# Attention: GpSimd adds the two key halves of the exponentials before TensorE sums them

### Which function is being tuned?

```python
xn = _rms_norm(x, g_norm) * (1.0 + scale) + shift
q, k, v = split(xn @ W_qkv)                       # 16 heads of 32
q = _rms_norm(q, g_q); k = _rms_norm(k, g_k)
logits = jnp.einsum('bhqd,bhkd->bhqk', q, k) * d ** (-0.5)
attn = jax.nn.softmax(logits, axis=-1)
o = jnp.einsum('bhqk,bhkd->bhqd', attn, v)        # -> [b, n, 512]
o = o + o @ W_out
# then x = x + ffn(o), where ffn is:
xq = fake_quant(o, 8, -1)                         # round(x / scale), scale = max|x| / 127 of the row
y = relu(xq @ fake_quant(kernel) + fake_quant(bias))
return fake_quant(y, 8, -1)
```

### What does the change do?

GpSimd adds the two key halves of `pT` for a group of four heads into a new tile `pS` (128 x 4 x 256, f32). `values` takes the product with v as before, waits for `pS`, and forms the sums from it with 4 matmuls in place of 16. The copies of x1 on GpSimd (`keep_x1`) now stand behind the adds of groups 2 and 3. The quantisation writes its intermediate to `zt` in place of `yq`, which is gone; `pS` has its size.

```diff
+        pS = sb("pS", [P, HPC, T])
-        yq = sb("yq", [P, TB, D])
...
-                    for which in range(2):
-                        for kt in range(TB):
-                            for r in range(HPC):
-                                n = m * HPC + r
-                                last = nc.tensor.matmul(A[(m + 1) % 2][DH * r:DH * r + DH, which * T:(which + 1) * T],
-                                                        ones[:, 0:DH] if which else v[:, kt, n * DH:(n + 1) * DH],
-                                                        pT[:, n % (2 * HPC), kt, :],
-                                                        start=(kt == 0), stop=(kt == TB - 1))
+                    for kt in range(TB):
+                        for r in range(HPC):
+                            n = m * HPC + r
+                            nc.tensor.matmul(A[(m + 1) % 2][DH * r:DH * r + DH, 0:T], v[:, kt, n * DH:(n + 1) * DH],
+                                             pT[:, n % (2 * HPC), kt, :], start=(kt == 0), stop=(kt == TB - 1))
+                    pe.wait_ge(pS_ready, b * KC + m + 1)
+                    for r in range(HPC):
+                        last = nc.tensor.matmul(A[(m + 1) % 2][DH * r:DH * r + DH, T:2 * T], ones[:, 0:DH], pS[:, r, :],
+                                                start=True, stop=True)
                     last.then_inc(pv_done, 1)
...
-                    step(nc.vector.tensor_scalar(yq[:, h, :], G[h][:], inv, MAGIC, ALU.mult, ALU.add))
-                    nc.vector.tensor_scalar(qn[:, h, :], yq[:, h, :], MAGIC, None, ALU.subtract).then_inc(q_ready, 1)
+                    step(nc.vector.tensor_scalar(zt[:, h, :], G[h][:], inv, MAGIC, ALU.mult, ALU.add))
+                    nc.vector.tensor_scalar(qn[:, h, :], zt[:, h, :], MAGIC, None, ALU.subtract).then_inc(q_ready, 1)
...
+                def add_halves(b, m):
+                    pool.wait_ge(exp_ready, b * HEADS + (m + 1) * HPC)
+                    if m:
+                        pool.wait_ge(pv_done, b * KC + m)
+                    own = pT[:, (m % 2) * HPC:(m % 2 + 1) * HPC]
+                    nc.gpsimd.tensor_tensor(pS[:], own[:, :, 0, :], own[:, :, 1, :], ALU.add).then_inc(pS_ready, 1)
...
-                    if f is not None:
-                        keep_x1(f)
+                    for m in range(KC):
+                        add_halves(b, m)
+                        if f is not None and m >= 2:
+                            keep_x1(f, m - 2)
```

More of the change, by code:

```diff
@@ L315, in layer0 @@
             sem("x1_ready"), sem("x1T_done"), sem("x1T_ready"), sem("x1_kept"))
-        pool_turn = sem("pool_turn")
+        pool_turn, pS_ready = sem("pool_turn"), sem("pS_ready")
         w_next = sem("w_next")
@@ L680, in scale_x, with keep_x1 @@
                                                 ).then_inc(xr_ready, 1)
[L682 to L685, removed]
+                def keep_x1(f, h):
+                    pool.wait_ge(x1_ready, f * TB + h + 1)
+                    nc.gpsimd.tensor_copy(x[:, f * TB + h, :], x1s[:, h, :]).then_inc(x1_kept, 1)
+                def add_halves(b, m):
[4 more added lines that the diff above has]
+                    nc.gpsimd.tensor_tensor(pS[:], own[:, :, 0, :], own[:, :, 1, :], ALU.add).then_inc(pS_ready, 1)
                 def turn(b, f, last_one=False):
@@ L708, in _ @@
                 turn(B - 1, B - 2, last_one=True)
-                keep_x1(B - 1)
+                for h in range(TB):
+                    keep_x1(B - 1, h)
         assert self.ysteps == YSTEPS, self.ysteps
```

### What did one profiled run look like?

The page is one execution under the profiler, slowest core; times in us unless marked ns, Lnnn a source line. Parts: engine busy times, 40 slices in busy tenths (PEclk is TensorE's granted clock), DMA queues, the critical chain, the costliest instruction groups (busy, mean ns, idle before and its releaser), DMA issues. The chain is left out here.

```text
span 2243.2 us, 99077 instructions
## 1 busy us (share of the span) xinstructions
PE 1960.6 (87%) x42171; PEld 1330.3 (59%) x42194; DVE 1361.6 (61%) x3275; ACT 826.9 (37%) x1694; POOL 768.3 (34%) x987
## 2 busy tenths in 40 slices
PE   3998889888867999999999999988778888888886
PEld 2544444444436777777777777766556566666663
DVE  3355565455665666666666666668756556566663
ACT  1222322232322222222222222225546666566663
POOL 0000000000013333333333333332347767677774
PEclk9799999999978999999999999989989999999998
DMA  6100000000102111111111121232279999999996
GB/s 234 53 1 0 0 0 0 0 0 0 57 14 31 21 26 21 25 22 24 23 24 24 21 26 21 26 87 90 87 193 243 230 244 243 228 235 244 242 240 122
DMA packets 95260, 191.96 MB, mean 86 GB/s; under 512 B 14424, under 2 KB 40448, under 8 KB 95216
## 3 DMA queue, kind: packets, MB, share of 16 engines
q1 hardware_dynamic: 63632, 115.86, 20.2%
q0 software_dynamic: 29184, 72.11, 15.8%
q10 hardware_dynamic: 2400, 3.42, 0.4%
HBM read 127.39 MB, written 43.58 MB: 76 GB/s over the span
## 5 line engine op out<-in xcount | busy, mean ns | idle before, releaser
L838 PE MATMUL bank<-whi,hx 128*8 128x128 bf16 (+1 forms) x20480 | 486.6, 222 | 31.9 <-DVE hx L1017 13.4
L838 PEld LDWEIGHTS bank<-whi,hx 128*8 128x8 bf16 (+1 forms) x20480 | 362.3, 114 | 134.3 <-DVE hx L1017 129.7
L1719 PE MATMUL bank<-xgT,wgu_hi 128*112 128x256 bf16 (+1 forms) x1536 | 269.9, 278 | 69.3 <-DVE xgT L1838 66.2
L838 PE MATMUL bank<-wlo,hx 128*8 128x128 bf16 (+1 forms) x12288 | 309.3, 219 | 1.2 <-issue 1.2
L1678 POOL DMA_INDIRECT out_rows<-y,slot_tok x128 | 225.0, 1758 | 152.2 <-issue 114.1
L1030 POOL COPY xT<-hx 128x32 f32 x256 | 62.2, 243 | 527.2 <-DVE hx L1017 527.2
L821 PE MATMUL bank<-w_in,xc 128*128 (+1 forms) x528 | 229.4, 518 | 0.0
L1719 PEld LDWEIGHTS bank<-xgT,wgu_hi 128*112 128x112 bf16 (+1 forms) x1536 | 176.9, 121 | 84.9 <-issue 78.1
L838 PEld LDWEIGHTS bank<-wlo,hx 128*8 128x8 bf16 (+1 forms) x12288 | 214.6, 95 | 1.5 <-issue 1.5
L926 ACT ACTIVATE dr<-rT 128x32 f32<-128x32 f32 x256 | 67.7, 264 | 394.1 <-DVE rT L1002 394.1
L1719 PE MATMUL bank<-xgT,wgu_lo 128*112 128x256 bf16 (+1 forms) x768 | 212.5, 277 | 0.0
(11 more groups left out here) (274 smaller groups left out, 3716.5 us busy)
## 6 DMA issues: line engine op xcount, KB each, us to landing
wgu<-in_w_gate_up SPq DMA_DIRECT2D x64, 704.0 KB, 5.6
gseed<-parts SPq DMA_DIRECT2D x199, 96.0 KB
wdn<-in_w_down SPq DMA_DIRECT2D x64, 224.0 KB, 3.5
wdn<-in_w_down SPq DMA_DIRECT2D x64, 128.0 KB, 4.7
x<-in_x SPq DMA_DIRECT2D x4, 1024.0 KB, 21.2
hs_rows<-rows SPq DMA_DIRECT2D x16, 256.0 KB, 2.4
out_rows<-x SPq DMA_DIRECT2D x16, 256.0 KB, 2.2
w_in<-in_W_qkv SPq DMA_DIRECT2D x1, 3072.0 KB, 26.2
```

Source lines behind the costliest of these rows:

```text
L838: last = nc.tensor.matmul(into[32 * j:32 * j + rows, 0:P], hk, part[:, k, at:at + P], start=False, stop=(a + 1 == len(passes) and k == KC ...
L1719: last = nc.tensor.matmul(out, wgu_part[s][j][:, k, cols], xgT[:, i, k, :], start=(k == 0 and (i, j) == PARTS[0]), stop=(k == KC - 1 and ( ...
```

### How long did it take before?

| | |
|---|---|
| measured, median of 3 | 2253.15 us |
| the profiled execution | 2245.35 us (span 2243.2 us) |
| PE, DVE, ACT, POOL busy | 87%, 61%, 37%, 34% |
| layer 0, with its set-up | to about 620 us of the span |
| exponentials of heads 0 to 3 end, turn of 372 to 406 us | 380.72 us |
| exponentials of heads 4 to 7 end | 384.61 us |
| exponentials of heads 8 to 11 end | 388.67 us |
| exponential of head 15 ends | 400.63 us |
| POOL, 300 to 400 us | 7.18 us busy |

### What was expected?

VectorE was taken to pace the middle of each attention turn, the last exponential and values(3) its end. 1.1 + 1.6 - 0.5 = 2.2 us a turn, over 7 turns 15 us, gave 2267 us, range 2254 to 2277.

### Did it help?

The kernel now needs 1.9% more time.

The kernel after takes 2298.41 us (median of 4 runs, 2295.51 to 2300.38) against 2253.79 us before (4 runs, 2252.8 to 2257.09): ratio 1.0191, interval 1.0169 to 1.0212, or 44.6 us slower. The forecast was 2267 us, and at most 2277 us. The direction was right, the size was not.

What follows compares the result with a forecast made beforehand.

Steps and rivals of the forecast that it cites:

- 1.1 us behind the first add: Layer 0 attention: qn write at 381.47 waits until 383.3, so second quantised tile and first sums come about 1.1 us late.
- 1.6 us behind the third: Third GpSimd add, behind the exponentials of heads 8 to 11, holds the zt passes for about 1.6 us more.
- That the adds hold VectorE: VectorE passes with two SBUF inputs, and the 128x512 tensor_scalars, wait while a GpSimd add (estimated 2.5 us) runs.
- What the holds cost: Waits of VectorE behind the first and third GpSimd adds: 1.1 and 1.6 us a turn.
- What the shorter sums save: TensorE: 12 of 16 sum matmuls per four heads go, 0.65 us at full clock, 1.3 at low; first and last on path.
- That some 0.5 us come back at the end of a turn: Turn's end: last add ends at 403.2 against sums that finished at 404.3; some 0.5 us come back.
- The strongest way to the other side: Tensor_scalars don't block, adds overlap freely; each turn gains 0.65 + 0.65 us, about 9 us, giving 2244 us; faster 0.13.

### Why was the prediction wrong in size, and right in direction?

The main cause of the 44.6 us (2253.79 to 2298.41 us) is in two parts of like size. A turn of layer 0, of which seven have a feed-forward beside the attention, grew from 71.69 to 78.49 us, by 6.8 us. 3.5 us of that are two VectorE passes that stand still while GpSimd adds: the quantised tile's write (1.98 us instead of 0.43) and the rescaling in the feed-forward (2.44 instead of 0.49). Another 3.4 us are TensorE at half its clock, some 20 us of a turn at the low level instead of 7: 2.1 us in the projection, 1.0 us around the first group's sums, and 0.4 us in the transposes that end a turn (each rounded). Against that stands 0.1 us, by which the last group's sums end sooner. The forecast had 2.2 us a turn: 1.1 us behind the first add, 1.6 us behind the third, and 0.5 us gained at the end. (Seven times 2.2 us on 2253 us is 2268 us; it gave 2267.)

- **That the adds hold VectorE: right.** It was read from a 32-element VectorE add that took 2.99 us beside a GpSimd add in the router. With the adds running but unused by TensorE, both holds were there (1.96 and 1.98 us) and the kernel took 2280.8 us against 2259.7 for the kernel before, about half of the loss. With the passes moved to PSUM, none of the 16 writes of the quantised tile took over 0.693 us, beside the same adds (the kernel still took 2293.71 us, since a one-element pass was now held, the freed passes ran slower and the clock stayed low). With no adds, or adds for the second and fourth group alone, VectorE was busy 39.8 us a turn as before, not 43.3. The Trainium skill, "SBUF — State Buffer", section "Who interferes with whom", lets a VectorE pass with two SBUF inputs, or in a two-port mode, wait out a GpSimd instruction that reads SBUF; the traces agree, down to a one-element pass with two inputs (1.98 us), while one-element passes with one input took 0.15 us beside the add.
- **What the holds cost: about right.** The forecast's 1.1 us for the first add was net of the 0.65 us that it took the shorter sums to save, so it had some 1.75 us for that hold and 1.6 us for the third add's, 3.35 us in all. The holds measured 1.55 and 1.95 us, 3.5 in all. Each add took 2.35 us where 2.5 was estimated.
- **What the shorter sums save: too large, and not there when it counted.** It counted 16 sum matmuls falling to 4. They fell from 8 to 4; the profile has two records for each. A group's sums went from 1.05 to 0.62 us, so 0.43 us are saved at full clock and not 0.65. Behind the first hold nothing came back: the first group's product with v and its sums ran at the low clock, and VectorE waited 3.45 us for them instead of 2.49.
- **That some 0.5 us come back at the end of a turn: wrong.** The last add ends 2.45 us behind the last exponential, and its sums take 1.08 us at the low clock, so they end 0.1 us sooner than the sums before, which took until 3.70 us behind it. With the transposes behind them at the low clock too, the turn ends 4.81 us behind the last exponential instead of 4.54. Before, TensorE ran at the low clock there as well, which hid the add. Where both kernels ran at full clock at this place, the fourth add cost 1.13 us a turn (70.59 against 69.46 us).
- **The step that failed most: no term for TensorE's clock.** The prediction priced everything at the clock that the kernel before had in each place. It put what the clock would cost at nothing and gave no reason. The projection alone went from 13.97 to 16.08 us with the same 32 records, 2.1 us a turn; with the 1.0 and 0.4 us named above the clock costs 3.4 us a turn, more than the whole forecast of 2.2. With adds for the second and fourth group alone, no VectorE pass was held, and the kernel was still 1.09% slower (2286.04 us) at a clock of 0.88. With no adds and only the shorter sums it gained nothing (ratio 0.9983): the two turns of six with the clock as before were 0.9 and 1.6 us shorter, the others 0.5 to 1.8 us longer. With TensorE repeating work while it would have waited, the kernel before fell from 2259.53 to 2236.04 us, and the changed one took 2280.61 us.
- **The strongest way to the other side** was that adds and passes overlap freely, at 2244 us. They don't; and with the adds left out and the sums kept short the kernel took 2258.28 us, where the kernel before took 2259.72 on the same chip.

What stays open: which feature of the new rhythm lowers the clock. It doesn't need the held passes (it came without them) nor the adds (it came in some turns without those), and where the tiles lie isn't it (with the shared buffer alone the ratio was 1.0006, though two of six turns of that run ran at 0.91 and 0.93 too). With TensorE kept busy by repeated work, the two kernels were still 44.6 us apart, so the two parts of the cause don't simply add: the changed kernel got the clock back only in part (0.93 to 0.98 in its turns, against 1.00 in five of six), and the fourth add costs more at full clock than at half.

### What carries over to other kernels?

Before moving work to GpSimd, list VectorE's passes that can meet it, and which of them have two SBUF inputs or run at the fast SBUF-to-SBUF rate; each can wait until the GpSimd instruction (2.35 us here) is over, however small it is. Where TensorE waits for others in each turn, read the granted clock stretch by stretch and not only its mean: here what the shorter sums saved came back as low clock, and repeated work in TensorE's waits made the kernel before 0.87% faster. Count a loop's matmuls in the code before pricing them from the profile's records.

### What did the runs show that was not expected?

- A VectorE pass of one element per partition was held for 1.98 us by an add on GpSimd.
- The same instructions in the same order took 70.59 us in one turn and 74.48 us in the next, with no pass held in either, at clocks of 1.00 and 0.94.
- TensorE given 70 more weight loads a turn (478 against 408), each with its matmul, finished the turn 2.2 us sooner (69.46 against 71.69 us).
- The GpSimd add of 128x1024 took 2.34 to 2.37 us in every one of its 32 calls, whether it met VectorE or not; where the two met in these turns, it was VectorE that waited.
